# Other level sizes, other places for give-backs, and one later load of results in a routed two-layer block

## The diff under test

The third level has 12 tiles and the fourth 4, so the fourth begins at slot 49 instead of 41 and the others begin where they did. Within the dispatches of the third level there are three give-backs, behind dispatches 18, 20 and 22 counted from 0, where there were seven. Behind each of the 8 dispatches of the fourth there are two, where there was one behind each of 16. The results of blocks 0 to 3 were loaded when 49 slots had been returned and those of blocks 4 and 5 at 55; now all six are loaded when 57 have been returned.

```diff
-LEVEL_TILES = ((8, 8, 8, 8), (8, 8, 8, 8))
-CLASS_ENDS = (((8,), (16,), (16, 24), (16, 24, 28, 32)), ((8,), (16,), (16, 24), (16, 24, 28, 32)))
+LEVEL_TILES = ((8, 8, 12, 4), (8, 8, 12, 4))
+CLASS_ENDS = (((8,), (16,), (16, 24, 28), (16, 24, 28, 32)), ((8,), (16,), (16, 24, 28), (16, 24, 28, 32)))
...
-RESULTS = tuple((((0, 4), LEVEL_STARTS[l][-1] + E), ((4, 6), TOPK * 24 + E - 1), ((6, 7), TOPK * 28 + E - 1))
+RESULTS = tuple((((0, 6), LEVEL_STARTS[l][-1] + E), ((6, 7), TOPK * 28 + E - 1))
                 for l in range(LAYERS))
...
-GIVE_BACK_AMONG = (((), (), (7, 9, 11, 12, 13, 14, 15), tuple(range(16))), ((), (), (7, 9, 11, 12, 13, 14, 15), tuple(range(16))))
+GIVE_BACK_AMONG = (((), (), (18, 20, 22), (0, 0, 1, 1, 2, 2, 3, 3, 4, 4, 5, 5, 6, 6, 7, 7)),
+                   ((), (), (18, 20, 22), (0, 0, 1, 1, 2, 2, 3, 3, 4, 4, 5, 5, 6, 6, 7, 7)))
...
-                            if issued in GIVE_BACK_AMONG[l][j]:
+                            for _ in range(GIVE_BACK_AMONG[l][j].count(issued)):
                                 give_back()
                             issued += 1
```

## The computation

```python
x = x + conv(ln_c(x))            # layer 0: linear attention; layer 1: whitening of channels
t = x.reshape(16, 256, 128)
# expert part, layer 0 (gelu) and layer 1 (silu, the softmax over the top 2)
probs = softmax(ln_t(t) @ Wr);  w, idx = top_k(probs, 2)
for e in range(8):               # W1[e]: 128 x 512, W2[e]: 512 x 128
    acc += gate[:, e] * (act(xf @ W1[e]) @ W2[e])
t = t + acc
```

## Where the time went without the edit

| | |
|---|---|
| median of 3 runs | 488.26 us (487.1 to 488.27) |
| the profiled execution's own time | 486.57 us |
| its span in the profile | 484.8 us |
| mean granted TensorE clock | 0.917 |
| busy: PE, DVE, ACT, POOL | 82%, 55%, 48%, 61% |
| give-backs (L619, POOL) x142 | 139.8 us busy |
| dispatches (L608, POOL) x128 | 127.1 us busy |
| up matmuls (L983, PE) x1136 | 154.5 us busy |
| down matmuls (L997, PE) x1136 | 152.5 us busy |

### Profiler output for the unedited kernel

How to read it: one execution, slowest core, us unless ns; L and a number is a source line. 1 busy time by engine, 2 the same in 40 slices (tenths; PEclk the granted TensorE clock), 3 DMA queues, 4 the chain that set the end, 5 groups by cost and what they waited for, 6 DMA issues and landing times.

```text
span 484.8 us, 11532 instructions
## 1 busy us (share of the span) xinstructions
PE 397.9 (82%) x3100; PEld 374.4 (77%) x3100; DVE 269.0 (55%) x1054; ACT 231.8 (48%) x507; POOL 294.4 (61%) x346
## 2 busy tenths in 40 slices
PE   4989686599999949999748478469899993999990
PEld 2677385599999949999728368468899992999990
DVE  5964958878333303336898669757833330333661
ACT  2965665474555414554464413137454551455540
POOL 7321477778777777776500006777777777777751
PEclk9999989599999979999958578879999998999996
DMA  6920012334232223475284001143333222345654
GB/s 225 343 69 0 8 50 62 99 107 103 61 100 78 69 82 109 112 232 153 76 273 119 0 2 39 51 100 95 97 88 93 74 79 66 105 115 163 240 169 141
DMA packets 40940, 51.48 MB, mean 106 GB/s; under 512 B 7888, under 2 KB 28752, under 8 KB 40752
## 3 DMA queue, kind: packets, MB, share of 16 engines
q1 hardware_dynamic: 32240, 32.90, 23.8%
q0 software_dynamic: 8640, 17.84, 10.8%
HBM read 28.79 MB, written 21.92 MB: 105 GB/s over the span
## 4 chain that ended last, share of the span: by engine, by line
PE 65%; DVE 14%; POOL 8%; DMA 5%; issue 5%; ACT 2%; SPq 1%; POOLq 0%; DVEq 0%
PE psum L983 25%; PE psum L997 24%; POOL slot_x L608 7%; PE psum L970 3%; DVE stats L1138 2%; PE psum L923 2%; DMA slot_x<-xn,slot 2%; PE psum L848 2%; PE psum L890 2%; PE psum L815 1%; PE psum L899 1%; DMA qkv<-slot_x 1%; PE psum L879 1%; DVE x_sb L1246 1%; DMA w_in<-in_L_ffn_Wg 1%
## 5 line engine op out<-in xcount | busy, mean ns | idle before, releaser
L619 POOL DMA_INDIRECT result<-qkv x142 | 139.8, 985 | 52.7 <-issue 30.8
L608 POOL DMA_INDIRECT slot_x<-xn,slot x128 | 127.1, 993 | 66.9 <-issue 33.7
L983 PE MATMUL psum<-xg_t,w_tile 128*128 128x128 f32 x1136 | 154.5, 280 | 2.1 <-DVE xg_t L1455 1.8
L997 PE MATMUL psum<-w_sb,h_t 128*128 x1136 | 152.5, 278 | 0.0
L983 PEld LDWEIGHTS psum<-xg_t,w_tile 128*128 128x128 f32 x1136 | 141.8, 196 | 3.8 <-DVE xg_t L1455 3.0
L997 PEld LDWEIGHTS psum<-w_sb,h_t 128*128 128x128 f32 x1136 | 140.1, 194 | 0.7 <-issue 0.2
L751 ACT ACTIVATE h_t<-psum 128x512 f32<-128x512 f32 x142 | 84.7, 596 | 108.8 <-PE psum L983 107.7
L1455 DVE COPY xg_t<-psum 128x128 f32<-128x128 f32 x142 | 41.2, 290 | 162.2 <-PE psum L970 154.6
L757 ACT ACTIVATE qkv<-psum,qkv 128x128 f32<-128x128 f32 x142 | 52.2, 368 | 45.4 <-PE psum L997 45.3
L1456 DVE COPY w_tile<-w_sb 128x512 f32 x142 | 61.1, 430 | 0.0
L970 PE MATMUL psum<-ident,qkv 128*128 128x128 f32 x142 | 39.4, 280 | 16.5 <-DMA qkv<-slot_x 16.5
(11 more groups left out here) (224 smaller groups left out, 433.9 us busy)
## 6 DMA issues: line engine op xcount, KB each, us to landing
qkv<-slot_x SPq DMA_DIRECT2D x142, 65.0 KB, 1.8
qkv<-result SPq DMA_DIRECT2D x16, 512.0 KB, 4.2
w_sb<-in_L_ffn_W SPq DMA_DIRECT2D x2, 2048.0 KB, 11.5
result<-qkv POOLq DMA_INDIRECT x142, 2.4
slot_x<-xn,slot POOLq DMA_INDIRECT x128, 2.4
out<-x_sb SPq DMA_DIRECT2D x8, 256.0 KB
slot_x<-empty SPq DMA_DIRECT2D x16, 65.0 KB, 1.8
x_sb<-in_x SPq DMA_DIRECT2D x1, 1024.0 KB, 8.2
```

What stands on the lines that cost most here:

```text
L608: nc.gpsimd.indirect_dma_start(slot_x[l], bass.IndirectOffsetOnAxis(ap=slot[:, k, t:t + 1], axis=0), xn[:, t, :], None).then_inc(dispatche ...
L619: nc.gpsimd.indirect_dma_start(result[l], bass.IndirectOffsetOnAxis(ap=xg.bitcast(I32)[:, n % RING, AIM:AIM + 1], axis=0), y[:, n % RING, ...
L983: last = nc.tensor.matmul(bank[2 + o][:, t * P:(t + 1) * P], w1_tile[:, o, t * P:(t + 1) * P], xg_t[:, o, :], start=True, stop=True)
L997: last = nc.tensor.matmul(bank[4 + o][:, 0:C], h_t[:, o, t * P:(t + 1) * P], w2_sb[:, e, t * C:(t + 1) * C], start=t == 0, stop=t == FT - 1)
```

## On the chip

Run time went up by 2.8%.

The kernel became slower: 500.8 us (median of 4 runs, 499.37 to 502.3) against 487.68 us (486.04 to 488.27, one run more than the three ahead of the prediction), a ratio of 1.0279 with a 95% interval of 1.0249 to 1.031. The profiled execution took 502.3 us with a span of 500.5 us; the one before took 486.57 us with 484.8 us. All lines of the new kernel are numbered one higher.

What follows compares the result with a forecast made beforehand. TensorE was taken to set the pace in both expert loops, one slot in 1.9 us, until it waits for data. Later additions of 14.4 us plus about 3 us for slow matmuls gave 505 us, between 498 and 510.

Steps and rivals of the forecast that it cites:

- The 57th give-back stays where it is: GpSimd's stream, both layers: same 64 dispatches and 56 give-backs ahead, so it stays at 216.66 and 450.54.
- The additions come 6.8 and 7.6 us later: VectorE in slot 60: first result block's addition not before about 223.4 and 457.3, against near 216.6 and 449.7.
- What is gained earlier only lengthens the wait: Slots ahead of the first addition: those that come sooner only wait longer, so earlier gains count nothing; no separate size.
- About 3 us for slow matmuls behind the waits: TensorE after the first addition's wait: first matmul group 1.71 us instead of 0.89, estimated 1 to 2 us each layer.
- the sum: Whole kernel: 14.4 us from the later first additions of both layers, plus about 3 us for slow matmuls.
- The third level's delay of about 3 us and 8 us: Third level: four more GpSimd instructions, 5 us, delay slots 25 and 26 by about 3 us, second layer 8 us.
- The way to a faster kernel: First addition finds its block in time: shorter fourth-level less longer third-level wait leaves 11 us, 477 us; faster 0.06.

## Afterwards

### Why the prediction was right, and which terms were off

**The main cause.** The change made the kernel 13.1 us slower because the results of blocks 0 to 3 are loaded at 57 returned slots instead of 49. The loss is VectorE's wait for the first result block, in place, in slot 60 of both layers: 11.14 and 10.33 us in the profile of the changed kernel, where it had been none. With that later load alone, in the old levels, the kernel took 503.17 us against 488.85; with the load of blocks 0 to 3 put back to 49 returned slots in the changed kernel, it took 480.97 us. With the late load kept and the additions moved from slot 60 to slot 67 it took 484.85 us.

**The 57th give-back stays where it is (right).** The prediction counted 64 dispatches and 56 give-backs in front of it in either order and put the first addition 6.7 us behind its start. In the second layer the 57th give-back began 157.30 us after the layer's first dispatch in both kernels (293.24 to 450.54 before, 301.43 to 458.73 after). In the first it began at 217.92 instead of 216.66, as the stream ran later there from the start: the last dispatch of the second level began at 101.81 instead of 100.19. The additions began 6.67 and 6.50 us behind it. Here the Trainium skill bears on one part of that: its page "DMA: Bandwidth & Descriptors", in "Anatomy of one DMA — SWDGE (gpsimd) path", fits a transfer issued from GpSimd as about 2.0 us and the bytes at 436 GB/s and puts most of the fixed part down to the receipt of the last write. For the 64 KB of a give-back that is an estimate of 2.15 us, and this trace has 2.24 us from the start of the 57th to its landing, so it agrees for this one; which part of it is the receipt no run here shows. Others take longer: with the load of blocks 0 to 3 put back, the 48th give-back of the first layer took 3.74 us.

**The additions come 6.8 and 7.6 us later (right, a little small in the first layer).** Measured were 224.59 against 216.61, or 7.98 us, and in the second layer 465.23 against 449.68, or 15.55 us. Of these 15.55, 7.73 had been carried into the second layer (its second level's last dispatch began at 342.47 instead of 334.74), which leaves 7.8 us.

**What is gained earlier only lengthens the wait (right).** The slots had gained 3.24 us at slot 60 of the first layer, and in the second 2.6 us if the 7.73 us are taken off (454.28 - 7.73 against 449.14). None of it arrived at the addition. The level plan is worth 7.9 us without the late load (480.97 against 488.85), but only 2.4 us under it (500.8 against 503.17, across two sets of runs). The reason is that VectorE takes its instructions in the order written: the transpose of slot 61 was ready at 214.7, and its copy began at 225.24, directly behind the addition. The Trainium skill says so for all engines but one: in "TensorE: Matmul & The Clock Gate", "Step-by-step: what each phase is for", TensorE is "the *only* engine that reorders", and that only with weight loads; the trace agrees by the numbers just given.

**About 3 us for slow matmuls behind the waits (mis-sized, and one term left out).** The prediction added 1 to 2 us for each layer, as the first group of matmuls behind a wait had taken 1.71 us instead of 0.89. More than one group was slow: TensorE's granted clock was 0.55 from 225.9 to 232.5, mostly the lower level of 1.2 GHz, after 9.38 us without a matmul. From the up matmuls of slot 61 to the last give-back the first layer lost 2.85 us (6.30 us late at the matmuls, 225.96 against 219.66, and 9.15 at the give-back) and the second 2.01 us (13.88, 466.61 against 452.73, and 15.89). But the sum left out that TensorE stood further ahead when the addition came: the up matmuls of slot 60 had run during the wait (214.52), where before they came behind the addition (217.77). So from the addition to the up matmuls of slot 61 it took 1.37 us instead of 3.05 in the first layer and 1.38 instead of 3.05 in the second, which gave back 1.7 us in each. What is left from the addition on is 1.17 and 0.34 us, 1.5 in all where the sum had 3.

**Between the layers and in the sum.** 1.4 us came back between the layers (9.15 at the last give-back, 7.73 at the second layer's second level). About 0.8 of it lies in one stretch of the second layer's mixer, which took 10.23 us at a granted clock of 0.59 where the kernel before had 11.02 us at 0.50; why the clock differed there was not tested. The sum of these steps, 7.98 + 1.17 - 1.42 + 7.82 + 0.34, is 15.89 us, and the span grew by 15.7. The medians differ by 13.1 us, less than the two spans, because the profiled execution of the changed kernel was the slowest of its four and that of the kernel before lay below its median. The prediction had 16.7 us from median to predicted time, and its 505 us lie 4.2 us above the measured median.

**The third level's delay of about 3 us and 8 us (right in the first layer, mis-sized in the second).** The prediction put four more instructions of GpSimd, or 5 us, in front of the third level. They are five, as the seventh give-back of the kernel before stands behind the last dispatch and not in front of it. From the second level's last dispatch to the third level's it took 36.73 us instead of 30.64 in the first layer and 37.20 instead of 29.92 in the second, 6.1 and 7.3 us more. In the first layer two transposes, one and two slots after 140.22, came at 143.67 and 146.79 instead of the 142.1 and 144.0 of the usual 1.9 us pace, 2.8 us late. In the second layer three in a row came at 384.73, 387.88 and 390.22 after 379.45, which is 5.1 us behind that pace and not 8. As the wait in slot 60 swallows this, it didn't touch the time.

**The way to a faster kernel (right way, too large).** The prediction put 477 us, a gain of 11 us, on a kernel whose first addition finds its block in time, without the terms of that gain. The kernel with the load of blocks 0 to 3 put back is nearly that one and took 480.97 us, a gain of 7.9 us, with 2.30 and 0.34 us of that wait left. Of these the first layer's copy of slot 60 to the up matmuls of slot 61 shows 0.7 us (4.31 us, against 3.59 with the additions at slot 67), the second layer's nothing (3.59), so the levels bring about 3 us less than predicted.

### What to carry to other kernels

A constant that is derived from another (here the load point, which follows the start of the last level) moves with it: look up who waits for it, and when the first reader comes. If a stream of work has a backlog, the n-th item of it comes at a time that depends on the count ahead of it and the stream's start, so a load that waits for a later item is late by that many items, however much faster the rest has become. And a wait in an in-order engine belongs behind the work that the bottleneck needs next, or late enough that it never waits.

### What the runs showed of the hardware

Little that was not expected. GpSimd's indirect DMAs of 128 rows kept a pace of mostly 1.26 us in a backlog in all kernels here, 0.96 us busy and 0.30 us between two, whether dispatch or give-back. A burst of six loads of 512 KB at once didn't disturb it: with the additions moved to slot 67 the burst was issued from 222.08 on, and up to 229 us the give-backs beside it kept that pace and the slots their 1.9 us. The granted clock over the stretch from 160 to 215 us rose from 0.94 to 1.00 (2.4 GHz) when the wait of the fourth level in it was gone; behind that wait, of 6.96 us, it had been 0.50 (1.2 GHz) from 177.5 to 182.0. So a wait that is removed gives back some time behind it as well.
